# Native fp32 products for q, z and Wv·Wo in a gated cross-attention and expert kernel

## The edit

- Wq, Wk, Wv and Wo are no longer split. q, z and Wv·Wo are computed by native fp32 products, one per pair of 128-row blocks, instead of three fp32r passes. The normalized input and q are kept as fp32 (`xn_t`, `q32`), each half copied by one of ScalarE and VectorE. z is still split for the scores.
- Wv·Wo moves from between q and z to behind the value products of the first tile; its sum with bo and its split move behind that, and ScalarE's cast of it stands ahead of the first casts of expert weights.
- Loads are issued in the order x (now one load), Wq, two context blocks, Wk, two context blocks, context rows, Wv, Wo; context blocks lie contiguous per partition. The column of biases is loaded from ScalarE's queue. Tokens map to partitions as pairs.
- Lows: all of the context's lows (`Y_LO`, `YE`) on VectorE, both halves of the context rows' lows on GpSimd; GpSimd casts the first context block.
- Wk is stored in overlapping parts (320 columns instead of 384). The router's `rt_c` lies in PSUM. 26 instead of 20 products of ones at the start.

```diff
+KW = 2 * P + DR
-WV = WK + C * 3 * P
+WV = WK + C * KW
-LN_BANKS, Q_BANKS, Z_BANKS, VO_BANK = (0, 3), (1, 2), (0, 3, 1), 7
+LN_BANKS, Q_BANKS, Z_BANKS, VO_BANK = (0, 3), (1, 2), (0, 3, 1), 6
-WARM_START, WARM_GAP, WARM_NORM = 20, 3, 16
+WARM_START, WARM_GAP, WARM_NORM = 26, 3, 16
...
         def _(sp):
-            for t in range(TILES):
-                sp.dma_start(x_in[:, t, :], x[t * P:t * P + P, :]).then_inc(ld_x[t], 16)
-            sp.dma_start(wa_raw[:, ATT_PARTS[0]], w_att[:, ATT_PARTS[0]]).then_inc(ld_wa[0], 16)
-            sp.dma_start(colp[:], cols).then_inc(ld_cols, 16)
-            for n in (2, 3, 1):
-                sp.dma_start(wa_raw[:, ATT_PARTS[n]], w_att[:, ATT_PARTS[n]]).then_inc(ld_wa[n], 16)
+            sp.dma_start(x_in[:], x.rearrange("(p t) d -> p t d", t=TILES)).then_inc(ld_x, 16)
+            def attention_weights(n):
+                sp.dma_start(wa[:, ATT_PARTS[n]], w_att[:, ATT_PARTS[n]]).then_inc(ld_wa[n], 16)
+
+            def context_block(b):
+                lo, hi = SB[b]
+                sp.dma_start(y_raw[:, 2 * lo:2 * hi], ctxT[:, 2 * lo:2 * hi]).then_inc(ld_y[b], 16)
+
+            attention_weights(0)
+            context_block(0)
+            context_block(1)
+            attention_weights(1)
+            context_block(2)
+            context_block(3)
+            for h in range(2):
+                sp.dma_start(yn_half(yn_raw[:, :, LO, :], h), yn_half(ctx, h)).then_inc(ld_yn[h], 16)
+            attention_weights(2)
+            attention_weights(3)
             sp.wait_ge(zeroed, 3)
             sp.dma_start(bo_rows[ONE_HI:ONE_HI + 1, D:C * D], b_o).then_inc(ld_bo, 16)
-            for b, (lo, hi) in enumerate(SB):
-                sp.dma_start(y_raw[:, :, lo:hi], ctxT[:, :, lo:hi]).then_inc(ld_y[b], 16)
-            for h in range(2):
-                sp.dma_start(yn_half(yn_raw[:, :, LO, :], h), yn_half(ctx, h)).then_inc(ld_yn[h], 16)
             sp.dma_start(rowp[:], rows.broadcast_to([P, NROW])).then_inc(ld_rows, 16)
...
         def _(pool):
...
-            pool.wait_ge(wa_split_hi[3], 1)
-            nc.gpsimd.tensor_tensor(wa_lo[:, ATT_PARTS[3]], wa_raw[:, ATT_PARTS[3]], f(wa_hi[:, ATT_PARTS[3]]),
-                                    ALU.subtract).then_inc(wa_split_lo[3], 1)
...
+            lo, hi = SB[0]
+            pool.wait_ge(ld_y[0], 16)
+            nc.gpsimd.tensor_copy(yk[:, Y:YB + 1, lo:hi], raw_block(0)).then_inc(y_hi[0], 1)
...
+            for h in range(2):
+                pool.wait_ge(yn_split_hi, h + 1)
+                nc.gpsimd.tensor_tensor(yn_half(yn[:, :, LO, :], h), yn_half(yn_raw[:, :, LO, :], h), f(yn_half(yn[:, :, HI, :], h)),
+                                        ALU.subtract).then_inc(yn_split_lo, 1)
...
         def _(act):
...
-            weights_high(0)
-            weights_high(2)
-            weights_high(3)
-            for c in range(C):
-                act.wait_ge(lnT_mm, c + 1)
-                nc.scalar.copy(xT_hi[:, c, :], ps[:, LN_BANKS[c], 0:TOK]).then_inc(lnT_hi, 1)
-            weights_high(1)
+            act.wait_ge(ld_x, 16)
+            nc.scalar.dma_start(colp[:], cols).then_inc(ld_cols, 16)
+            act.wait_ge(lnT_mm, 1)
+            nc.scalar.copy(xn_t[:, 0, :], ps[:, LN_BANKS[0], 0:TOK]).then_inc(lnT_act, 1)
+            context_high(1)
...
+            keys_high(A)
             context_high(2)
+            keys_high(B)
+            keys_high(E)
             context_high(3)
             rows_high(0)
-            rows_high(1)
             act.wait_ge(ld_rows, 16)
             nc.scalar.activation(tanh_g[:], rowp[:, R_G:R_G + 2], ACT.Tanh).then_inc(tanh_done, 1)
...
             exponent(0)
-            act.wait_ge(wvo_sum, 1)
-            nc.scalar.copy(wvo_hi[:], vo[:].rearrange("p (c n) -> p c n", c=C)).then_inc(wvo_act, 1)
+            rows_high(1)
             for i in range(4):
                 probs_high(0, i)
+            exponent(1)
+            act.wait_ge(wvo_sum, 1)
+            nc.scalar.copy(wvo_hi[:], ps[:, VO_BANK, :].rearrange("p (c n) -> p c n", c=C)).then_inc(wvo_act, 1)
             sets_high(0, 2)
-            exponent(1)
             probs_high(1, 0)
...
         def _(dve):
...
+            dve.wait_ge(lnT_mm, C)
+            nc.vector.tensor_copy(xn_t[:, 1, :], ps[:, LN_BANKS[1], 0:TOK]).then_inc(lnT_dve, 1)
+            dve.wait_ge(one_rows, 1)
+            context_low(0)
             dve.wait_ge(ld_cols, 16)
...
+            dve.wait_ge(q_mm, C)
+            nc.vector.tensor_scalar(q32[:, 1, :], ps[:, Q_BANKS[1], 0:TOK], colp[:, BQ + 1:BQ + 2], None, ALU.add).then_inc(q_dve, 1)
+            context_low(1)
...
+            keys_low(A, slice(0, P), A_LO)
+            context_low(2)
+            keys_low(B, slice(DR, P), B)
+            keys_low(E, slice(ONE_LO, ONE_LO + 1), E)
+            context_low(3)
...
-                nc.vector.tensor_scalar(rt_c[:], rt_n[:], 2.0, 0.5, ALU.is_lt, ALU.mult).then_inc(r_chain, 1)
+                nc.vector.tensor_scalar(c_ps, rt_n[:], 2.0, 0.5, ALU.is_lt, ALU.mult).then_inc(r_chain, 1)
...
         def _(pe):
...
+            pe.wait_ge(ld_wa[0], 16)
             for c in range(C):
...
+                pe.wait_ge(lnT_act if c == 0 else lnT_dve, 1)
+                for e in range(C):
+                    start = WQ + c * D + e * P
+                    m = nc.tensor.matmul(ps[:, Q_BANKS[e], 0:TOK], wa[:, start:start + P], xn_t[:, c, :],
+                                         start=(c == 0), stop=(c == C - 1))
...
+            pe.wait_ge(ld_wa[1], 16)
             for part in (A, B, E):
...
+                for c in range(C):
+                    pe.wait_ge(q_act if c == 0 else q_dve, 1)
+                    start = WK + c * KW + {A: 0, B: P, E: P + DR}[part]
+                    m = nc.tensor.matmul(ps[:, Z_BANKS[part], 0:TOK], wa[:, start:start + P], q32[:, c, :],
+                                         start=(c == 0), stop=(c == C - 1))
+                m.then_inc(z_mm, 1)
+
+            def value_weights():
+                pe.wait_ge(ld_wa[2], 16)
+                pe.wait_ge(ld_wa[3], 16)
+                pe.wait_ge(t_dve, 4)
+                for j in range(C):
+                    for c in range(C):
+                        start = WV + c * D + j * P
+                        m = nc.tensor.matmul(ps[:, VO_BANK, j * D:j * D + D], wa[:, start:start + P], wa[:, WO + c * D:WO + c * D + D],
+                                             start=(c == 0), stop=(c == C - 1))
+                m.then_inc(wvo_mm, 1)
...
             for i in range(4):
                 value_product(0, i)
+            value_weights()
             prob_transposes(1)
             value_transposes(0)
```

More of the change, by code:

```diff
@@ L194, in build @@
         state = sb("state", [P, TILES, D])
-        wa_hi = sb("wa_hi", [P, WA], F32R)
-        wa_raw = at("wa_raw", [P, WA], F32, place[0])
-        wa_lo = sb("wa_lo", [P, WA], F32R)
+        wa = sb("wa", [P, WA])
         bo_rows = sb("bo_rows", [P, C * D])
-        vo = sb("vo", [P, C * D])
         wvo_hi = sb("wvo_hi", [P, C, D], F32R)
@@ L211, in build @@
         ln_xn = sb("ln_xn", [P, TILES, D])
-        q_hi = sb("q_hi", [P, C, TOK], F32R)
-        q_lo = sb("q_lo", [P, C, TOK], F32R)
+        xn_t = sb("xn_t", [P, C, TOK])
+        q32 = sb("q32", [P, C, TOK])
         zt = sb("zt", [P, 4, TOK], F32R)
@@ L242, in build @@
         prob = [sb(f"prob{t}", [P, KB * P]) for t in range(TILES)]
-        y_raw = at("y_raw", [P, 2, KPAD], F32, place[0])
+        y_raw = at("y_raw", [P, 2 * KPAD], F32, place[0])
         pT_hi = [sb(f"pT_hi{t}", [P, KB * P], F32R) for t in range(TILES)]
@@ L272, in build @@
         gt_ps, eq_ps = (router_part(TILES * NE * (2 + NE * i), True) for i in range(2))
+        c_ps = router_part(TILES * NE * (2 + 2 * NE))
         ld_cols, ld_rows, ld_norm, ld_bo, ld_small = (sem(n) for n in (
             "ld_cols", "ld_rows", "ld_norm", "ld_bo", "ld_small"))
-        ld_x = [sem(f"ld_x{t}") for t in range(TILES)]
+        ld_x = sem("ld_x")
         ld_wa = [sem(f"ld_wa{n}") for n in range(len(ATT_PARTS))]
@@ L285, in build @@
             "zeroed", "ident_done", "warm_done", "pads_done", "tri_done", "half_done", "one_rows", "twos", "small_hi", "small_lo"))
[L286 to L289, removed]
+        y_lo, ye_lo, yn_split_hi, yn_split_lo = (sem(n) for n in ("y_lo", "ye_lo", "yn_split_hi", "yn_split_lo"))
+        y_hi = [sem(f"y_hi{b}") for b in range(len(SB))]
         w_split_hi = [sem(f"w_split_hi{s}") for s in range(WSETS)]
@@ L292, in build @@
         tanh_done = sem("tanh_done")
-        ln_st, ln_ag, ln_var, ln_rs, ln_done, lnT_mm, lnT_hi, lnT_lo = (sem(n) for n in (
-            "ln_st", "ln_ag", "ln_var", "ln_rs", "ln_done", "lnT_mm", "lnT_hi", "lnT_lo"))
+        ln_st, ln_ag, ln_var, ln_rs, ln_done, lnT_mm, lnT_act, lnT_dve = (sem(n) for n in (
+            "ln_st", "ln_ag", "ln_var", "ln_rs", "ln_done", "lnT_mm", "lnT_act", "lnT_dve"))
```

(124 more changed lines are left out.)

4 lines of the change are left out of this document (removed).

## What the kernel has to compute

```python
def attention(x, y):                    # x: 2048x256 normalized, y: 1601x192
    q = x @ Wq + bq
    k = y @ Wk + bk;  v = y @ Wv + bv
    attn = softmax(q @ k.T / sqrt(32))  # one softmax over the whole width
    return (attn @ v) @ Wo + bo

x = x + tanh(g_xattn) * attention(layernorm(x), ctx)
xf = layernorm(x)
for j in range(2):
    gate = xf @ router_W[j] + router_b[j]
    weights = softmax of the two gates that win with gate_bias[j] added
    z  = sum over 6 experts of weights * (silu((xf@Wup+bup)@Wg+bg) * (xf@Wup+bup)) @ Wdown + bdown
    z += the same for two shared units
    xf = rms_norm(xf + z) * norm_w[j]
x = x + tanh(g_ffn) * xf
```

## The kernel as it stood

| | us |
|---|---|
| median of 3 runs | 125.11 (124.18 to 131.84) |
| the profiled execution, its own time | 124.3 |
| its span on the slowest core | 121.5 |
| busy: TensorE / its weight loads | 109.7 / 106.2 |
| busy: VectorE, ScalarE, GpSimd | 90.1, 73.8, 49.6 |
| chain that ended last | TensorE 67%, ScalarE 8%, VectorE 6%, GpSimd 6%, DMA 5% |

### Profiler output for the unedited kernel

The page is one execution under the profiler, slowest core; times in us unless marked ns, Lnnn a source line. Parts: engine busy times, 40 slices in busy tenths (PEclk is TensorE's granted clock), DMA queues, the critical chain, the costliest instruction groups (busy, mean ns, idle before and its releaser), DMA issues.

```text
span 121.5 us, 2347 instructions; the slowest of 8 cores (120.2 to 121.6 us)
## 1 busy us (share of the span) xinstructions
PE 109.7 (90%) x828; PEld 106.2 (87%) x828; DVE 90.1 (74%) x218; ACT 73.8 (61%) x160; POOL 49.6 (41%) x62
## 2 busy tenths in 40 slices
PE   6936999996999989998999999999999999999940
PEld 6826997895998979998999999988999999999940
DVE  0647279899785764999799677962786899578892
ACT  4046739687687966788776577333458666554530
POOL 7604246998307999997432441430000000000221
PEclk9995589999999999999999999999999999999999
DMA  5899999989994000000000000000000000000002
GB/s 77 152 264 305 266 322 267 283 296 380 322 337 167 26 0 0 0 0 5 0 0 0 0 5 0 0 0 3 5 0 0 0 5 0 0 3 0 0 0 86
DMA packets 5573, 10.86 MB, mean 89 GB/s; under 512 B 805, under 2 KB 4026, under 8 KB 5434
## 3 DMA queue, kind: packets, MB, share of 16 engines
q1 hardware_dynamic: 5562, 10.72, 29.9%
HBM read 10.45 MB, written 0.26 MB: 88 GB/s over the span
## 4 chain that ended last, share of the span: by engine, by line
PE 67%; ACT 8%; DVE 6%; POOL 6%; DMA 5%; issue 3%; SPq 2%; POOLq 1%; DVEq 0%; ACTq 0%
PE ps L951 54%; DMA wa_raw<-w_att 5%; PE ps L1029 3%; POOL w_lo L438 3%; POOL yk L404 2%; PE ps L1064 2%; ACT pT_hi L520 2%; PE ps L974 2%; PE ps L1051 2%; DVE rt_c L860 2%; PE ps L1098 1%; DVE aa L807 1%; PE ps L1068 1%; ACT L546 1%; DVE acc L896 1%
## 5 line engine op out<-in xcount | busy, mean ns | idle before, releaser
L438 POOL TENSOR_TENSOR w_lo<-w_raw,w_hi 128x512 fp32r<-128x512 f32 x22 | 28.6, 1331 | 18.4 <-ACT w_hi L481 18.4
L795 DVE SCALAR_TENSOR_TENSOR h_lo<-ps,colp,h_hi 128x256 fp32r<-128x256 f32 x32 | 14.0, 478 | 10.2 <-ACT h_hi L565 10.1
L565 ACT ACTIVATE h_hi<-ps,colp 128x256 fp32r<-128x256 f32 x32 | 13.5, 473 | 7.8 <-PE ps L951 7.3
L573 ACT ACTIVATE sg<-ps,colp 128x256 f32<-128x256 f32 x32 | 13.4, 471 | 7.4 <-PE ps L951 7.2
L951 PE MATMUL ps<-xT_hi,w_hi 128*128 128x256 f32 x64 | 17.0, 288 | 0.3 <-ACT xT_hi L553 0.2
L951 PE MATMUL ps<-h_hi,w_hi 128*128 128x256 f32 x64 | 16.7, 284 | 0.0
L951 PE MATMUL ps<-xT_hi,w_lo 128*128 128x256 f32 x64 | 16.7, 282 | 0.0
L951 PE MATMUL ps<-h_hi,w_lo 128*128 128x256 f32 x64 | 16.5, 280 | 0.0
L458 POOL TENSOR_TENSOR a_lo<-aa,a_hi 128x256 fp32r<-128x256 f32 x2 | 1.5, 742 | 33.4 <-ACT a_hi L584 33.4
L951 PE MATMUL ps<-w_hi,a_hi 128*128 128x256 f32 x56 | 14.5, 280 | 0.0
L951 PE MATMUL ps<-w_lo,a_hi 128*128 128x256 f32 x56 | 14.4, 280 | 0.0
(11 more groups left out here) (158 smaller groups left out, 261.7 us busy)
## 6 DMA issues: line engine op xcount, KB each, us to landing
w_raw<-w_ffn SPq DMA_DIRECT2D x6, 768.0 KB, 14.5
y_raw<-ctxT SPq DMA_DIRECT2D x3, 400.0 KB, 7.8
w_raw<-w_ffn SPq DMA_DIRECT2D x1, 1024.0 KB, 11.8
wa_raw<-w_att SPq DMA_DIRECT2D x3, 256.0 KB, 5.6
yn_raw<-ctx SPq DMA_DIRECT2D x1, 672.0 KB, 10.8
yn_raw<-ctx SPq DMA_DIRECT2D x1, 576.0 KB, 11.5
y_raw<-ctxT SPq DMA_DIRECT2D x1, 402.0 KB, 9.4
wa_raw<-w_att SPq DMA_DIRECT2D x1, 384.0 KB, 6.7
```

Source lines behind the costliest of these rows:

```text
L438: nc.gpsimd.tensor_tensor(w_lo[s][:, mat(m)], w_raw[s][:, mat(m)], f(w_hi[s][:, mat(m)]), ALU.subtract).then_inc(w_split_lo[s], 1)
L565: nc.scalar.activation(h_hi[:, n % 2, c, :], ps[:, H_BANKS[n % 3], c * TOK:c * TOK + TOK], ACT.Identity, bias=colp[:, BU + C * k + c:BU + ...
L573: nc.scalar.activation(sg[:, n % 2, c, :], ps[:, G_BANKS[n % 2], c * TOK:c * TOK + TOK], ACT.Silu, bias=colp[:, BG + C * k + c:BG + C * k ...
L795: nc.vector.scalar_tensor_tensor(out=h_lo[:, n % 2, c, :], in0=ps[:, H_BANKS[n % 3], c * TOK:c * TOK + TOK], scalar=colp[:, BU + C * k + c ...
```

## Measured

Slower: a run takes 2.2% more time than it did.

The kernel became slower: 126.44 us (median of 6 runs, 126.36 to 127.46), against the kernel before a ratio of 1.0215 with an interval of 1.0183 to 1.0248. The profiled execution took 126.39 us, with a span of 124.6 us on its slowest core (121.5 before).

A forecast was written before the change was run, and what follows sets the result against it. The prediction took the first 45 us as bound by a chain through loads, ScalarE, VectorE and TensorE, not one engine. From 124.3 us it took 1.7 (front) and 0.5 (router), giving 122.1, stated as 122.3, between 119.6 and 124.5.

The forecast's parts named there:

- the first exponential 3.4 us earlier: Front of the kernel: the first exponential, at 23.71 before, was put at about 20.3, behind the tanh on ScalarE.
- 1.7 us longer forecast: First exponential to second normalization: of the 3.4 us earlier start, only about 1.7 us were expected to be left.
- q can start about 3 us earlier: Front of the kernel: removing the weight splits that hold up q lets its products start about 3 us earlier.
- the first tile's scores can end about 5 us earlier: Front, TensorE: without the weight splits, the first tile's scores end about 5 us earlier, though little reaches the end.
- lets the exponential start at about 20.3: Front, ScalarE: the first exponential follows the tanh, whose load stands behind the same bytes in both orders; 3.4 us earlier.
- Wv·Wo comes to some 1 to 2 us: Behind the first tile's value products, TensorE: four native fp32 products for Wv times Wo cost some 1 to 2 us.
- ScalarE waits for it before its casts of expert weights: Before the second normalization: ScalarE's wait for Wv times Wo holds the expert casts, which feed GpSimd's lows at 37.96.
- 1.7 us as left over: At the second normalization: the gain remaining from the earlier front, about 1.7 us, with bounds of 0.5 and 4.
- 0.5 us is the most that the router returns: Router's 2.07 us VectorE step, now writing PSUM: returns at most 0.5 us, since TensorE idles only 0.57 us there.
- The way that I named for slower: Costlier native products and ScalarE's wait for Wv times Wo push expert casts later: about 126 us; slower given 0.08.
- The other half of that way: Part of the slower case, on TensorE: native products cost more than two passes of twice the columns.

## Afterwards

### Why the prediction was wrong

I forecast 122.3 us, 1.6% faster than the 124.3 us of the profiled execution; the kernel took 126.44 us, 2.15% slower than before (1.0183 to 1.0248), outside of my range and on the other side. Nearly all of the miss is in one term. I had put the first exponential 3.4 us earlier, and it came 1.5 us later. The stretch from it to the second normalization came out near the forecast (1.7 us longer forecast, 2.0 measured), and the router's step gave a little more than I allowed it.

**What made it slower.** Two losses of like size, less one gain. The late bias columns, whose load moved to ScalarE's queue behind x, put the first exponential 1.5 us later (24.3 instead of 22.8 us, median of the cores): z, the product of q with Wk, had to wait for them, and on seven of eight cores TensorE's clock fell during the wait. The product Wv·Wo, moved behind the first tile's value products, made the stretch from there to the second normalization 2.0 us longer (20.5 instead of 18.5). The stretch after the normalization gave 0.95 us back. The first loss is shown by putting the column's load back alone: the first exponential started at 22.8 us again, and the median span of a core fell from 123.45 to 121.8 us. Of the second, ScalarE's order is shown: with the cast of Wv·Wo alone moved later in ScalarE's list the stretch fell to 19.6 us (the ratio, 1.0119 with an interval of 1.0038 to 1.0201, is not clear of the 1.0215 without it). The other 1.1 us is not shown by a run; it is read from the chain, where Wv·Wo's products take 1.75 us of TensorE; a kernel without them there was not run.

**That q can start about 3 us earlier** came out at 2.0 us (7.9 instead of 9.9 us, median of the cores). **That the first tile's scores can end about 5 us earlier** is the step that failed: the row maximum, which needs all of them, was ready at 24.3 instead of 22.6 us. I followed the products and left out what turns q into an operand: the bias columns. The diff showed their load leave its place behind Wq for a place behind the landing of x. In the changed kernel the load is issued at 4.09 us, when 2.4 MB of other loads (x, Wq, Wk and the four context blocks) had been or were being issued, and takes 10.48 us to land, instead of 5.3 us on the same core before. The wait has a second price: with TensorE idle for 4.93 us, the granted clock fell to 0.50 and z took 5.43 us on the core with the longest span, instead of the 2.83 us on the one core whose clock did not fall. When TensorE was kept busy with products of ones during the same wait, z took 2.8 us on all cores, and the ratio fell from 1.0215 to 1.0088 although the column was as late as before. The 5 us were too many in any case: with both small loads (the bias columns and the tanh's row) early, z waited for Wk until 11.4 us (median), and the row maximum was ready at 19.6 us, 3.0 us earlier than before the change.

**That the tanh, whose load stands behind the same bytes in both orders, lets the exponential start at about 20.3** failed twice. In the changed kernel the tanh was not the gate: on seven of eight cores the exponential waited for the row maximum, 2.24 us behind the tanh on the core with the longest span. And the tanh itself was late, because I took one core's landing for all. On seven of eight cores the row load landed later after the change (median 23.0 instead of 21.5 us): SyncE was held 5.40 us while it issued the loads of Wv and Wo, and issued the row load at 13.66 us instead of 11.18. The tanh started at 20 to 23.7 us, by core. So it became the gate as soon as the column was early: ScalarE then stood up to 4.5 us before the tanh, which is why an early column alone put the front only level with the kernel before. With the row load moved ahead as well, the exponential started at 19.6 us, and the median span of a core was 119.3 us, 1.3 under the kernel before (the time of the whole kernel, 122.89 and 125.91 us in two executions, settles nothing). So the faster q is real in the front, and two small loads hid it.

**That Wv·Wo comes to some 1 to 2 us, and that ScalarE waits for it before its casts of expert weights,** was right in mechanism and in size: four native products took 1.76 us at the full clock, ScalarE stood 3.81 us before the cast, and I did expect most of the early start to be lost there. But I took 1.7 us as left over, out of 3.4 us in front that did not exist.

**That 0.5 us is the most that the router returns** was too small: the step fell from 2.07 us to 0.17, and the stretch from the normalization to the end became 0.95 us shorter. No run put that step back alone, but on two cores of the kernel before it took only 0.90 us, and there the stretch was already 0.6 us or more shorter (79.05 and 79.10 us, median of all 79.7). A later start of the stretch is not what shortened it: with both small loads early the stretch began at 39.5 to 42.4 us, on six of eight cores earlier than before the change, and took 78.7 us all the same. TensorE's idle time in one window of 4 us was not a bound on the gain.

**The way that I named for slower**, ScalarE's casts pushed later by Wv·Wo, is one of the two losses; 0.9 us of its 2.0 are ScalarE's order. The other half of that way, native products that cost more than I took them for, did not come: by 12 fp32r passes of 0.12 us the same product would have taken 1.4 us (an estimate from the spacing of the passes before), so its new place cost more than its new form.

### What to carry to other kernels

When a diff makes one operand ready earlier, list everything else that the consumer waits for, small bias and scale loads first, and price each by the bytes issued ahead of it in the new order and on the slowest core. A wait of TensorE of some microseconds can have a second price behind it, the same work at half the granted clock, as it did here on seven of eight cores; the core that waited longest, 4.93 us, paid both and had the longest span. And a small load that gated little before can become the gate once the work ahead of it is quicker: look at what each engine's next instruction in its list waits for, not only at the chain of the old kernel.

### What the runs showed of the hardware

- A 17 KB load issued on ScalarE's queue at 4.09 us landed 10.48 us later, and 2.9 to 3.7 us later when issued at the start; on SyncE's queue, behind x and Wq, it landed within 3.1 to 4.8 us. A queue of its own did not let it pass the loads that had been issued before it. The Trainium skill states in "DMA: Bandwidth & Descriptors", section "Issuing engines are not separate DMA queues", that loads of either engine run on the same 16 DMA engines and interleave. The delay agrees with shared engines; how the two queues interleave on them no run here shows.
- A native fp32 product of 128x128 by 128x256 shows as two matmul records. The twelve records of the six products for z took 2.83 us at the full clock and 5.43 us where the clock had fallen to the lower level, so a product costs 0.47 us at the full clock, where three fp32r passes, 0.12 us apart in the kernel before, had done the work.
- The length of TensorE's wait alone did not decide whether its clock fell: with the bias columns' load alone put back, one core waited 2.29 us for Wk and took 4.54 us for z; with both small loads early and the cast of Wv·Wo later, another waited 3.15 us and took 2.86 us.
- VectorE's 128x12 step of the router, which took 2.07 us with its result in SBUF while GpSimd made the lows of the expert weights, took 0.17 us with its result in PSUM, GpSimd as busy as before. In the second round of the kernel before, with GpSimd idle, the same step took 0.16 us with its result in SBUF. After the change:

```profile
56.12 0.17 DVE L844 TENSOR_SCALAR ps<-rt_n 128x12 f32<-128x12 f32 x1
```

  The lows of the context, with two operands in SBUF, went from 1.0 us to 0.57 us (means of the 128x400 form) when GpSimd no longer made its own lows beside them. On core 5 of the kernel before, the one of three that ran while GpSimd was idle took 0.57 us, the two that began during a GpSimd low 1.18 and 1.24 us. The Trainium skill ("SBUF — State Buffer", section "Who interferes with whom") names a pair of ports that VectorE and GpSimd share: in VectorE's two-port modes the one that issues first holds it for a whole instruction, and an instruction of VectorE with two inputs in SBUF contends with one of GpSimd that reads SBUF. The lows agree with that. The router's step agrees in kind only: it was held up 1.9 us, longer than one of GpSimd's instructions lasts (1.3 us), and no run shows in which mode it ran.
